# A new order of late query projections, row transposes and convolution inside an attention turn

### Which function is being tuned?

```python
h = layernorm(conv(x) + bias + mean_of_frame_pairs(x)) * gamma + beta
h = h + attention(layernorm(h))      # 16 heads, 4 kv heads, window 256, 30 * tanh(s / 30)
h = h + experts(layernorm(h))        # router, top 2 of 8, gelu between w_in and w_out
```

### What was edited?

The jobs of a turn get another order on every engine. Before: v, transposes of the next rows, second scores, late q projections, convolution, third scores. After: v, late q projections, second scores, transposes, third scores, convolution. ScalarE's copies and VectorE's subtractions follow. On VectorE the convolution's sum and first norm move from the second pair to the third, and the moments of the second norm (`front_moments`) from the third pair to the fourth, with a wait of VectorE for its own earlier moments.

```diff
--- before.py
+++ after.py
@@ -91,8 +91,8 @@
 def jobs_of(back, front, attention=True):
 
     out = list(QKV) if attention else []
+    out += LATE_QS if attention else []
     out += XT if front else []
-    out += LATE_QS if attention else []
     out += CV if front else []
     out += WO if back else []
     out += X2T + ["g", "l"] if back else []
@@ -854,9 +854,6 @@
                     n = b * PAIRS + p
                     if p == 0 and isinstance(b, int) and b == 0:
                         act.wait_ge(split_lo, 3)
-                    if p == 1:
-                        for j in range(EARLY_Q, PAIRS):
-                            q_hi(tn, j)
                     act.wait_ge(scores, n + 1)
                     if not (isinstance(b, int) and b == 0 and p < NP_):
                         act.wait_ge(pv_done, 2 * n + (2 - 2 * NP_))
@@ -869,7 +866,10 @@
                     s.activation(buf, buf, ACT.Exp, scale=SOFTCAP).then_inc(exped, 1)
                     if p >= LAG:
                         raise_a(n - LAG, p - LAG)
-                    if p == 0 and tn.front:
+                    if p == 0:
+                        for j in range(EARLY_Q, PAIRS):
+                            q_hi(tn, j)
+                    if p == 1 and tn.front:
                         xt_hi(tn)
                     if p == 4 and tn.back:
                         copy_rows(b - 1)
@@ -1230,20 +1230,22 @@
                     if p == 0:
                         if not (isinstance(b, int) and b == 0):
                             invert(n - 1, PAIRS - 1)
-                        if tn.front:
-                            xt_lo(tn, hi_count(b, EARLY_Q + 2))
                         for j in range(EARLY_Q, PAIRS):
-                            q_low(tn, j, j + 3 + (TT if tn.front else 0))
+                            q_low(tn, j, j + 3)
                     if p == 1 and tn.front:
-                        conv_add(tn, b + 1)
-                        front_norm(b + 1)
+                        xt_lo(tn, hi_count(b, PAIRS + 2))
                     if p == 2:
                         if tn.front:
-                            front_moments(b + 1)
+                            conv_add(tn, b + 1)
+                            front_norm(b + 1)
                         if isinstance(b, int) and b == BATCHES - 1:
                             first_table()
                         if tn.back:
                             residual(tn, b - 1)
+                    if p == 3 and tn.front:
+                        if tn.back:
+                            dve.wait_ge(var_ready[2], b)
+                        front_moments(b + 1)
                     if p == 3 and tn.back:
                         back_xn(b - 1)
                     if p == 5 and tn.back:
@@ -1677,6 +1679,9 @@
                     score(n, p)
                     if p == 0:
                         project_values(tn)
+                        for j in range(EARLY_Q, PAIRS):
+                            project_query(tn, j)
+                    if p == 1:
                         if tn.front:
                             pe.wait_ge(x_in, 32 * (b + 2))
                             transposes(tn)
@@ -1686,11 +1691,8 @@
                         pe.wait_ge(drained, tn.upto("v2"))
                     if p >= LAG:
                         values(n - LAG, p - LAG)
-                    if p == 1:
-                        for j in range(EARLY_Q, PAIRS):
-                            project_query(tn, j)
-                        if tn.front:
-                            conv(tn)
+                    if p == 2 and tn.front:
+                        conv(tn)
                     if p == 2 and tn.back:
                         pe.wait_ge(weights_in[2], 64)
                         output(tn, b - 1)
```

### What does the profiler show before the change?

How to read it: one execution, slowest core, us unless ns; L and a number is a source line. 1 busy time by engine, 2 the same in 40 slices (tenths; PEclk the granted TensorE clock), 3 DMA queues, 4 the chain that set the end, 5 groups by cost and what they waited for, 6 DMA issues and landing times.

```text
span 889.8 us, 15392 instructions
## 1 busy us (share of the span) xinstructions
PE 766.9 (86%) x4432; PEld 671.3 (75%) x4433; DVE 562.3 (63%) x1542; ACT 456.0 (51%) x701; POOL 367.7 (41%) x417
## 2 busy tenths in 40 slices
PE   3298989989999998998999899897668898999872
PEld 3287888878788887887878888785457787888762
DVE  3676775685795687568578558768865644444442
ACT  2085754853763675484386367566434343444330
POOL 3304343356156236335615633513772532333452
PEclk9699999999999998998999899999999999999997
DMA  7001100111211111021011100332721323222572
GB/s 237 0 1 41 45 23 16 63 30 36 63 36 44 52 36 41 20 63 34 35 53 44 44 18 28 98 120 81 233 75 44 95 72 102 70 71 65 174 244 88
DMA packets 47128, 60.86 MB, mean 68 GB/s; under 512 B 10250, under 2 KB 35778, under 8 KB 47088
## 3 DMA queue, kind: packets, MB, share of 16 engines
q1 hardware_dynamic: 35360, 40.35, 15.2%
q0 software_dynamic: 4896, 12.35, 3.9%
q10 hardware_dynamic: 6832, 7.66, 2.8%
HBM read 43.35 MB, written 17.87 MB: 69 GB/s over the span
## 4 chain that ended last, share of the span: by engine, by line
PE 49%; DVE 19%; issue 13%; ACT 8%; POOL 5%; DMA 4%; SPq 1%; DVEq 0%; ACTq 0%; POOLq 0%
PE ps L1512 15%; PE ps L1608 8%; PE ps L1596 5%; DVE qs L1180 3%; PE ps L1581 3%; PE ps L1582 3%; PE ps L1597 3%; DVE prob L1149 2%; PE ps L1752 2%; PE ps L1753 2%; PE ps L1754 2%; ACT prob L869 2%; PE ps L1738 2%; PE ps L1598 2%; DVE prob L1152 1%
## 5 line engine op out<-in xcount | busy, mean ns | idle before, releaser
L689 POOL TENSOR_TENSOR ot<-ring,recip 64x376 f32<-64x376 f32 x128 | 132.3, 1033 | 257.5 <-DMA recip<-sum_reciprocals 251.1
L864 ACT ACTIVATE prob<-ps 128x1488 f32<-128x1488 f32 x64 | 90.4, 1412 | 123.3 <-PE ps L1582 123.1
L1596 PE MATMUL ps<-prob,vo 128*128 128x376 f32 x256 | 107.1, 500 | 12.4 <-DVE ring L1134 11.1
L1581 PE MATMUL ps<-qs,kh 128*128 128x376 f32 (+2 forms) x384 | 109.7, 311 | 5.1 <-ACT prob L864 5.1
L1582 PE MATMUL ps<-qs,kl 128*128 128x376 f32 (+2 forms) x384 | 100.5, 297 | 0.0
L869 ACT ACTIVATE prob<-prob 128x1488 f32<-128x1488 f32 x64 | 92.5, 1446 | 1.9
L1180 DVE TENSOR_TENSOR qs<-ps,qs 64x376 fp32r<-64x376 f32 x128 | 70.0, 547 | 21.4 <-ACT qs L837 18.8
L1512 PE MATMUL ps<-ew,fxh 128*128 x216 | 73.0, 419 | 9.7 <-issue 8.7
L1752 PE MATMUL ps<-ew,fhh 128*128 x216 | 67.3, 312 | 15.0 <-DVE fhl L1438 10.9
L1147 DVE TENSOR_TENSOR prob<-prob,causal 128x256 f32<-128x256 f32 x64 | 35.5, 555 | 68.1 <-ACT prob L869 68.0
L1581 PEld LDWEIGHTS ps<-qs,kh 128*128 128x128 f32 x384 | 73.5, 191 | 5.9 <-DVE qs L1180 2.9
(11 more groups left out here) (230 smaller groups left out, 1957.9 us busy)
## 6 DMA issues: line engine op xcount, KB each, us to landing
recip<-sum_reciprocals SPq DMA_DIRECT2D x124, 94.0 KB, 2.7
xt_rows<-expert_rows SPq DMA_DIRECT2D x54, 129.0 KB, 2.0
x_sb<-x SPq DMA_DIRECT2D x8, 512.0 KB
ew<-w_in ACTq DMA_DIRECT2D x4, 512.0 KB, 4.1
ew<-w_out ACTq DMA_DIRECT2D x4, 512.0 KB, 5.1
ew<-w_in SPq DMA_DIRECT2D x4, 512.0 KB, 5.4
ew<-w_out SPq DMA_DIRECT2D x4, 512.0 KB, 6.4
sums<-ring SPq DMA_DIRECT2D x124, 1.5 KB
```

Source lines behind the costliest of these rows:

```text
L689: last = g.tensor_tensor(ot[rows, p, :], ring[rows, slot, half, :], recip[rows, slot, :], ALU.mult)
L864: s.activation(buf.rearrange("p (r c) -> p r c", r=3), ps[:, S_BANK:S_BANK + 3, 0:REG], ACT.Tanh, scale=SCALE / SOFTCAP).then_inc(capped, 1)
L1581: t_.matmul(dst, kh[:, g, cols], qs[:, half, j, kt * P:QW], start=True, stop=False)
L1596: t_.matmul(dst[:, 0:QW], vo[:, 0, g, :], r[:, 0:W0], start=True, stop=False)
```

### How long did it take before?

| | before |
|---|---|
| median of 3 runs (us) | 888.02 |
| lowest and highest (us) | 887.78, 889.04 |
| profiled execution: time, span (us) | 891.66, 889.8 |
| mean granted TensorE clock in it | 0.955 |
| busy: PE, DVE, ACT, POOL (us) | 766.9, 562.3, 456.0, 367.7 |

### What happened to the run time?

Run time went up by 2.7%.

| | before | after |
|---|---|---|
| median (us) | 888.41 | 912.16 |
| lowest to highest of 4 runs (us) | 887.78 to 889.04 | 909.50 to 915.61 |
| ratio, 95% interval | | 1.0269 [1.0231, 1.0308] |
| profiled execution: time, span (us) | 891.66, 889.8 | 913.39, 911.5 |
| mean granted TensorE clock | 0.955 | 0.942 |

The kernel became 23.75 us slower. TensorE runs the same 4432 products, but is busy 9.8 us longer.

The account below looks back on a forecast made before the run. TensorE was taken to set the pace in the attention turns, so only TensorE waits removed or added count. Sum: 888 - 5 (early part) + 19 (late wait) + 1 (last turn) = 903 us; predicted 902 us, range 891 to 910.

Parts of the forecast that it names:

- The late wait: Ahead of the router's transposes: start at about 302.4 in place of 299.26, 3.1 us of new TensorE wait in six turns, 19 us.
- The clock behind the late wait: After the router's transposes start: the forecast's sum has no term for a lower TensorE clock there.
- the old wait: Ahead of the late q projections: TensorE stands 20.7 us in six steady turns until VectorE has drained the transposed rows.
- The early part: Transposes after late q projections: end at about 270.6 where late projections ended at 271.2; gain about 0.7 us, seven turns, 5 us.
- The last turn: Last attention turn: loses about 1 us, since its late projections no longer cover the second tanh.
- slack in the router chain: Router chain: slack takes up the 3.1 us and seven turns each keep 1.4 us from the early part: 878 us.

### Why was the prediction right in its direction and too small in its size?

The forecast was 902 us (its sum was 903), 14 us slower, with 910 as the upper bound; 912.16 was measured, 23.75 us slower. Main cause: moving the second norm's moments behind the fourth mask holds up the router's transposes. With that move alone the old kernel took 912.89 us; with it alone undone the new one took 892.30, 1.0029 times the kernel before with an interval that reaches down to 0.9998.

Two steps of the forecast failed: it put the clock behind the new late wait at nothing, and it counted on a gain of 5 us in the early part that did not come. Step by step:

- *The late wait, 3.1 us in each of six turns, 19 us.* Right in mechanism and size: 18.3 us of waits, none over 3.1, and the stretch from output projection to router's transposes grew by 19.2 us. With GpSimd's two reciprocal roots exchanged, so that the ready one went first, the wait fell to 0.56 us a turn and the time to 894.53 us.
- *The clock behind the late wait.* This is the term left out. The forecast saw the slow clock behind the old wait, but put none behind the new one. After 3 us without work the granted clock stood at 0.50 (1.2 GHz), against 1.00 (2.4 GHz) at the same place before; in four of six turns the stretch from the router's transposes to the logits took 9.25 to 9.53 us instead of 6.53, in the other two 6.56 and 6.57. That is 11.3 us over six turns, of which 5.8 reached the next turn; waits for the ring copy fell from 6.9 to 3.6 us, so part of it went into idle time that was there already.
- *The early part, a gain of 0.7 us in each of seven turns, 5 us, from late projections put ahead of the row transposes.* The step was right that the wait moves to the second and third transposes (20.7 us before, 19.2 after), since VectorE drains in the same place, behind a mask that takes 5.2 us beside GpSimd. But the gain was reckoned from the late projections as the dropped clock had stretched them, with transposes that pay no such drop. The clock dropped behind the new wait as well, in five of six turns: in one of them it was 0.57 over the 3.5 us from the third transpose on, against 0.53 over 3.5 us behind the old wait. With the moments put back, so that only the early part is new, the kernel was 3.2 us above the old one, with an interval from no difference to 0.6% slower. In the trace this stretch was 2.7 us shorter in six turns; it was 4.1 us shorter with the moments moved alone, where nothing early had changed, so this is no measure of the order.
- *The last turn, 1 us lost, since late projections no longer cover a tanh.* The turn lost 0.25 us in the trace, but TensorE's wait for the tanh there fell from 2.6 to 1.6 us, so the reason did not hold; it decides nothing.
- *The way to a faster kernel, slack in the router chain.* The wait found none: it stood in full in each of the six turns. Only the slow clock behind it was partly taken up.

The range ended too low because both failed steps erred the same way: a gain of 5 us that did not come, and 5.8 us of clock that had no term.

The early wait could be taken away: with the moments put back and the late queries drained ahead of the first mask it vanished, and the early stretch of six turns shrank by 21.5 us. The kernel then took 889.75 us, no faster than before, since the next wait, for GpSimd behind its scatters, came forward. Why the last turn lost 7.8 us in that run is only partly clear: 4.8 us of it lie ahead of the output projection, where its trace shows TensorE idle for 6.3 us until GpSimd has scaled the attention's output; the rest stays open.

### What carries over to other kernels?

An operation moved on one engine also moves everything behind it on the engines that serve it in a fixed order: look at which ready work will queue behind it, as a ready root did here on GpSimd, which cost VectorE 2.4 us in the turn shown. Price a new TensorE wait with the stretch after it as well, at the lower clock if the rows show that a wait of like length was followed by one. Where a gain is reckoned from a stretch that ran at the lower clock, ask whether the new order keeps a wait that brings the lower clock back. And when a wait is removed, name the engine that feeds the next step; here each of two reorders only moved it on.

### What did the runs show that was not expected?

The clock did not answer alike to like waits. Behind the waits of 0.56 us, with GpSimd's roots exchanged, it stayed at 1.00 in all six turns. Behind the waits of 2.9 to 3.1 us of the full change it fell to 0.50 in four turns; in the other two it was 1.00 behind the wait (from 233.3 to 274.0 and from 390.2 to 432.0 us), and the router's stretch took 6.57 and 6.56 us. With the moments moved alone the same waits were followed in all six turns by a clock of 0.69 to 0.70 over the next 5 to 6 us, and the router's stretch took 8.04 to 8.17 us. Why the clock falls at once, later or not at all stays open.
